# The second layer's mixture of experts, computed sparse: tokens sent to expert regions and handled in 39 tiles of 128 rows

### Which function is being tuned?

```python
def _L1_ffn_ref(hidden_states, router_w, gate_up_w, down_w, shared_gate_w, shared_up_w, shared_down_w):
    D, I, E, K = (256, 128, 8, 2)
    x = hidden_states.reshape(-1, D)
    T = x.shape[0]
    shared = jax.nn.silu(x @ shared_gate_w) * (x @ shared_up_w) @ shared_down_w
    logits = x @ router_w
    top_val, top_idx = jax.lax.top_k(logits, K)
    probs = jnp.zeros_like(logits).at[jnp.arange(T)[:, None], top_idx].set(jax.nn.sigmoid(top_val))
    xin = probs.T[:, :, None] * x[None]
    gu = jnp.einsum('etd,edf->etf', xin, gate_up_w)
    gate, up = jnp.split(gu, 2, axis=-1)
    h = jax.nn.silu(gate) * up
    expert_out = jnp.einsum('eti,eid->etd', h, down_w)
    combined = shared + expert_out.sum(axis=0)
    return combined
...
x = x + _L1_ffn_ref(_layernorm(x, axis=-1), ...)
```

### Which lines change?

The dense stage is replaced by a sparse one. While the shared expert is computed per batch, the router picks two experts per token, and the rank of each token among the chosen ones gives it a row in the region of its expert in device memory (8 regions of 2,176 rows). GpSimd scatters the rows there by indirect DMA, twice per batch. VectorE then plans 39 tiles of 128 rows: which expert each has and at which row it starts; 8 copies fill up the last tile of each region with zero rows. For each tile SyncE reads the start row into a register and loads 128 rows, TensorE reads the expert's number into a register and takes its weights, VectorE finds each row's probability and the place to send it back to, and GpSimd scatters the result to a second array in device memory. At the end both results of each token are loaded and added, and the output is stored. Left out of the diff: constants, buffers, the removed dense functions (shown above), the rest of the routing (in the manner of the first layer's), and the 11 small VectorE operations of the plan.

```diff
+REGION1 = NB * T + T
+TILES1 = NB * TOP1 + EX1 - 1
+ROWS1 = EX1 * REGION1 + (EX1 - 1) * T
+ROW1 = D + 3 * TOP1
...
+        t_xT = m_hT
+        t_y = m_hc
+        t_own = sb("t_own", [128, TOP1])
...
-        def mlp_tensor(pe, done):
...
+        def route_tensor(pe, done):
+            def step(n):
+                if live(n, 1):
+                    pe.wait_ge(l_hT_ready, n)
+                    await_count(pe, l_hid_ready, n - 2)
+                    for t in range(KT):
+                        mm = nc.tensor.matmul(bank[:, SGU[(n - 1) % 2], 0:2 * I1], l_hT[:, n - 1, t, :],
+                                              wgu[:, EX1, t, :], start=(t == 0), stop=(t == KT - 1))
+                    mm.then_inc(l_gu_in_psum, 1)
+                if live(n, 0):
+                    pe.wait_ge(l_h_ready, n + 1)
+                    await_count(pe, l_hT_ready, n)
+                    for t in range(KT):
+                        mm = nc.tensor.transpose(bank[:, 0, t * T:(t + 1) * T],
+                                                 rows[:, n, t * 128:(t + 1) * 128], ident)
+                    mm.then_inc(l_hT_in_psum, 1)
+                if live(n, 2):
+                    pe.wait_ge(l_hid_ready, n - 1)
+                    await_count(pe, l_hidT_ready, n - 2)
+                    nc.tensor.transpose(bank[:, 3, 0:T], l_hid[:, n % 2, 0:I1], ident).then_inc(l_hidT_in_psum, 1)
+                if live(n, 0):
+                    pe.wait_ge(l_hT_ready, n + 1)
+                    await_count(pe, l_prob_ready, n)
+                    for t in range(KT):
+                        mm = nc.tensor.matmul(bank[:, 1, 0:EX1], l_hT[:, n, t, :], l_wr[:, t, :],
+                                              start=(t == 0), stop=(t == KT - 1))
+                    mm.then_inc(l_logit_in_psum, 1)
+                if live(n, 2):
+                    pe.wait_ge(l_hidT_ready, n - 1)
+                    await_count(pe, x_ready, done + n - 2)
+                    nc.tensor.matmul(bank[:, 4, 0:D], l_hidT[:, 0, :], wdn[:, EX1, :],
+                                     start=True, stop=True).then_inc(l_out_in_psum, 1)
...
+        def plan_vector(dve):
...
+        def tile_tensor(pe):
+            expert = {}
+            pe.wait_ge(l_hid_ready, NB)
+            pe.wait_ge(l_hidT_ready, NB)
+            pe.wait_ge(l_hT_ready, NB)
+            pe.wait_ge(l_prob_ready, NB)
+            pe.wait_ge(l_plan_ready, 1)
+            for n in range(TILES1 + 3):
+                c = EX0 + n
+                if n < TILES1:
+                    pe.wait_ge(d_x_in[c % XBUF], 16 * (c // XBUF + 1))
+                    pe.wait_ge(d_xT_ready, c)
+                    for t in range(KT):
+                        mm = nc.tensor.transpose(bank[:, 7, t * T:(t + 1) * T],
+                                                 d_x[:, c % XBUF, t * 128:(t + 1) * 128], ident)
+                    mm.then_inc(d_xT_in_psum, 1)
+                if live(n, 1, TILES1):
+                    expert[n - 1] = pe.value_load(l_expert[0:1, n - 1:n], min_val=0, max_val=EX1)
+                    pe.wait_ge(d_xT_ready, c)
+                    pe.wait_ge(d_hid_ready, c - 2)
+                    for t in range(KT):
+                        mm = nc.tensor.matmul(
+                            bank[:, SGU[(c - 1) % 2], 0:2 * I1], t_xT[:, (c - 1) % 2, t, :],
+                            wgu[:, bass.ds(expert[n - 1], 1), t, :], start=(t == 0), stop=(t == KT - 1))
+                    mm.then_inc(d_gu_in_psum, 1)
+                if live(n, 2, TILES1):
+                    pe.wait_ge(d_hid_ready, c - 1)
+                    pe.wait_ge(d_hidT_ready, c - 2)
+                    nc.tensor.transpose(bank[:, 3, 0:T], l_hid[:, c % 2, 0:I1], ident).then_inc(d_hidT_in_psum, 1)
+                if live(n, 3, TILES1):
+                    pe.wait_ge(d_hidT_ready, c - 2)
+                    pe.wait_ge(d_y_ready, c - 4)
+                    nc.tensor.matmul(bank[:, (c - 3) % 2, 0:D], l_hidT[:, (c - 3) % 2, :],
+                                     wdn[:, bass.ds(expert.pop(n - 3), 1), :], start=True,
+                                     stop=True).then_inc(d_y_in_psum, 1)
+
+        def tile_scalar(act):
+            for n in range(TILES1 + 4):
+                c = EX0 + n
+                if n < TILES1:
+                    act.wait_ge(d_xT_in_psum, c + 1)
+                    act.wait_ge(d_gu_in_psum, c - 1)
+                    nc.scalar.copy(t_xT[:, c % 2].rearrange("p t c -> p (t c)"),
+                                   bank[:, 7, 0:D]).then_inc(d_xT_ready, 1)
+                if live(n, 2, TILES1):
+                    act.wait_ge(d_hidT_in_psum, c - 1)
+                    act.wait_ge(d_y_in_psum, c - 3)
+                    nc.scalar.copy(l_hidT[:, c % 2, :], bank[:, 3, 0:T]).then_inc(d_hidT_ready, 1)
+                if live(n, 1, TILES1):
+                    act.wait_ge(d_gu_in_psum, c)
+                    act.wait_ge(d_to_ready, c)
+                    act.wait_ge(d_hid_ready, c - 2)
+                    nc.scalar.activation(l_sig[:, (c - 1) % 2, 0:I1], bank[:, SGU[(c - 1) % 2], 0:I1],
+                                         ACT.Sigmoid, scale=t_w[:, (c - 1) % 4, 0:1]).then_inc(d_sig_ready, 1)
+                if live(n, 4, TILES1):
+                    act.wait_ge(d_y_in_psum, c - 3)
+                    act.wait_ge(y_stored[c % 2], 16 * ((c - 4) // 2))
+                    nc.scalar.copy(t_y[:, c % 2, :], bank[:, c % 2, 0:D]).then_inc(d_y_ready, 1)
+
+        def tile_vector(dve):
+            count = dve_chain
+
+            def own(n, c):
+
+                x = d_x[:, c % XBUF, :]
+                if n == 0:
+                    dve.wait_ge(l_plan_ready, 3)
+                dve.wait_ge(d_x_in[c % XBUF], 16 * (c // XBUF + 1))
+                dve.wait_ge(y_stored[c % 2], 16 * ((c - 4) // 2 + 1))
+                count.did(nc.vector.tensor_scalar(t_own[:, :], x[:, D + 2 * TOP1:ROW1], l_of[:, 0, n:n + 1],
+                                                  None, ALU.is_equal))
+                count.sync(dve)
+                count.did(nc.vector.tensor_tensor(
+                    t_picked[:, :, :], x[:, D:D + 2 * TOP1].rearrange("p (a k) -> p a k", a=2),
+                    t_own[:, :].unsqueeze(1).to_broadcast([128, 2, TOP1]), ALU.mult))
+                count.sync(dve)
+                count.did(nc.vector.tensor_reduce(t_w[:, c % 4, :], t_picked[:, :, :], AX.X, ALU.add))
+                count.sync(dve)
+                nc.vector.tensor_scalar(t_to[:, c % 4:c % 4 + 1], t_w[:, c % 4, 1:2], float(NOWHERE), None,
+                                        ALU.add).then_inc(d_to_ready, 1)
+
+            for n in range(TILES1 + 1):
+                c = EX0 + n
+                if n < TILES1:
+                    own(n, c)
+                if live(n, 1, TILES1):
+                    p1 = (c - 1) % 2
+                    prob = t_w[:, (c - 1) % 4, 0:1]
+                    dve.wait_ge(d_sig_ready, c)
+                    dve.wait_ge(d_hidT_in_psum, c - 2)
+                    count.did(nc.vector.scalar_tensor_tensor(
+                        l_sig[:, p1, 0:I1], bank[:, SGU[p1], 0:I1], prob, l_sig[:, p1, 0:I1], ALU.mult, ALU.mult))
+                    count.sync(dve)
+                    nc.vector.scalar_tensor_tensor(
+                        l_hid[:, p1, 0:I1], bank[:, SGU[p1], I1:2 * I1], prob, l_sig[:, p1, 0:I1],
+                        ALU.mult, ALU.mult).then_inc(d_hid_ready, 1)
+
+        def combine_vector(dve, done):
+            dve.wait_ge(x_ready, done)
+            for b in range(NB):
+                dve.wait_ge(ring_in[b % OBUF], 32 * EX0 // RING + 16 * (b // OBUF + 1))
+                for k in range(TOP1):
+                    if k:
+                        dve_chain.sync(dve)
+                    ins = nc.vector.tensor_tensor(x_sb[:, b, :], o_y[:, b % OBUF, k, :], x_sb[:, b, :], ALU.add)
+                    if k < TOP1 - 1:
+                        dve_chain.did(ins)
+                ins.then_inc(o_ready, 1)
+
+        def moe1_gpsimd(pool):
...
+            for b in range(NB):
+                if b % RG == 0:
+                    pool.wait_ge(l_slot_ready, b // RG + 1)
+                    pool.wait_ge(l_h_ready, b + RG)
+                for k in range(TOP1):
+                    pool.indirect_dma_start(
+                        out=xp1_dram, out_offset=bass.IndirectOffsetOnAxis(ap=l_slot[:, b, k:k + 1], axis=0),
+                        in_=rows[:, b, 0:ROW1], in_offset=None, bounds_check=ROWS1 - 1,
+                        oob_is_err=False).then_inc(l_sent, 16)
+            for n in range(TILES1):
+                pool.wait_ge(d_to_ready, EX0 + n + 1)
+                pool.wait_ge(d_y_ready, EX0 + n + 1)
+                pool.indirect_dma_start(
+                    out=back1_dram, out_offset=bass.IndirectOffsetOnAxis(ap=t_to[:, n % 4:n % 4 + 1], axis=0),
+                    in_=t_y[:, n % 2, :], in_offset=None, bounds_check=TOP1 * NB * T - 1,
```

(224 more changed lines are left out.)

124 lines of the change are left out of this document (40 added, 84 removed).

### What does the profiler show before the change?

The page is one execution under the profiler, slowest core; times in us unless marked ns, Lnnn a source line. Parts: engine busy times, 40 slices in busy tenths (PEclk is TensorE's granted clock), DMA queues, the critical chain, the costliest instruction groups (busy, mean ns, idle before and its releaser), DMA issues.

```text
span 1093.5 us, 21427 instructions
## 1 busy us (share of the span) xinstructions
PE 895.9 (82%) x7168; PEld 561.8 (51%) x7168; DVE 654.0 (60%) x2033; ACT 425.9 (39%) x1113; POOL 289.6 (26%) x464
## 2 busy tenths in 40 slices
PE   1899999869779997885077658786999799999998
PEld 0566666645445554453044335543555456666665
DVE  3788788655436543888066678884555245555544
ACT  1344444404335563220022313334888533333332
POOL 2000001134354541277633313232455200000000
PEclk9999999869889998997599866776999989999999
DMA  4000000014631140000057383201111000000000
GB/s 145 1 1 1 1 0 0 2 46 148 227 116 31 31 127 1 20 24 5 14 157 222 104 284 95 73 0 30 37 38 38 6 1 10 10 10 10 10 10 19
DMA packets 57446, 57.58 MB, mean 53 GB/s; under 512 B 8395, under 2 KB 53731, under 8 KB 57361
## 3 DMA queue, kind: packets, MB, share of 16 engines
q1 hardware_dynamic: 52752, 53.90, 15.7%
q0 software_dynamic: 4608, 2.58, 0.9%
HBM read 40.65 MB, written 24.63 MB: 60 GB/s over the span
## 4 chain that ended last, share of the span: by engine, by line
PE 53%; DVE 17%; issue 9%; DMA 8%; POOL 6%; ACT 3%; SPq 3%; DVEq 1%; POOLq 0%; ACTq 0%
PE bank L1718 12%; PE bank L735 9%; PE bank L1730 6%; PE bank L487 3%; PE bank L1022 3%; DMA c_ctx<-in_context 3%; PE bank L514 2%; PE bank L761 2%; PE bank L786 2%; DMA back_dram<-d_y,d_to 2%; DMA d_x<-xp_dram 2%; POOL xp_dram L1360 2%; POOL rstd L448 2%; PE bank L1041 2%; PE bank L1707 1%
## 5 line engine op out<-in xcount | busy, mean ns | idle before, releaser
L839 ACT ACTIVATE c_e<-bank 128x512 f32<-128x512 f32 x256 | 131.8, 601 | 102.4 <-PE bank L786 80.6
L1718 PE MATMUL bank<-wgu,h_all 128*128 128x512 f32 (+1 forms) x320 | 140.5, 563 | 0.0
L883 DVE TENSOR_REDUCE c_max<-bank 128x2 f32<-128x512 f32 x128 | 83.1, 683 | 78.4 <-PE bank L761 78.4
L448 POOL TENSOR_TENSOR rstd<-moments,minus_half 128x1 f32<-128x1 f32 x80 | 49.5, 619 | 237.6 <-DVE moments L442 237.6
L1822 DVE SCALAR_TENSOR_TENSOR m_sig<-bank,l_p,m_sig 128x128 f32<-128x128 f32 x144 | 44.7, 347 | 98.3 <-ACT m_sig L1777 98.3
L1777 ACT ACTIVATE m_sig<-bank,l_p 128x128 f32<-128x128 f32 x144 | 45.8, 364 | 102.2 <-PE bank L1718 101.7
L1360 POOL DMA_INDIRECT xp_dram<-rows,m_slot x64 | 63.1, 986 | 55.8 <-issue 53.9
L1730 PE MATMUL bank<-wdn,h_all 128*128 128x256 f32 x288 | 74.7, 379 | 0.0
L1718 PEld LDWEIGHTS bank<-wgu,h_all 128*128 128x128 f32 x320 | 55.6, 194 | 34.6 <-issue 32.7
L735 PE MATMUL bank<-c_e,c_vT 128*32 128x256 f32 x1024 | 69.4, 389 | 4.7 <-DVE c_att L871 4.5
L1730 PEld LDWEIGHTS bank<-wdn,h_all 128*128 128x128 f32 x288 | 54.6, 190 | 32.9 <-issue 28.7
(11 more groups left out here) (238 smaller groups left out, 1880.4 us busy)
## 6 DMA issues: line engine op xcount, KB each, us to landing
back_dram<-g_y SPq DMA_DIRECT2D x16, 512.0 KB, 4.5
wgu<-in_W_gu SPq DMA_DIRECT2D x32, 256.0 KB, 2.8
g_y<-back_dram SPq DMA_DIRECT2D x16, 512.0 KB, 4.1
c_ctx<-in_context SPq DMA_DIRECT2D x32, 128.0 KB, 2.3
c_vT_in<-in_contextT SPq DMA_DIRECT2D x32, 128.0 KB, 2.2
wdn<-in_W_down SPq DMA_DIRECT2D x32, 128.0 KB, 3.1
xp_dram<-g_y SPq DMA_DIRECT2D x5, 536.0 KB, 4.7
d_x<-xp_dram SPq DMA_DIRECT2D x32, 83.8 KB, 2.8
```

The lines of the kernel that those rows point to most:

```text
L448: nc.gpsimd.tensor_tensor(rstd[:, bass.ds(b, 1)], moments[:, b, 1:2], minus_half[:, 0:1], ALU.pow).then_inc(ready or rstd_ready, 1)
L839: nc.scalar.activation(c_e[:, b % 2, par, j, :], bank[:, banks[j], :], ACT.Exp, scale=scale).then_inc(cross["e_ready"], 1)
L883: nc.vector.tensor_reduce(c_max[:, t % 2, par, :, at:at + 1], bank[:, ring0(t, 8 * par + j), :].rearrange("p (a m) -> p a m", a=2), AX.X, ...
L1718: mm = nc.tensor.matmul(bank[:, 2 + par, 0:w], l_hT[:, (u - 2) % HBUF, t, :], wgu[:, 2 * i:2 * i + len(pair_experts(i)), t, :], start=(t = ...
```

### How long did it take before?

| what | value |
|---|---|
| median of 3 runs | 1096.52 us (1095.17 to 1100.96) |
| the profiled execution's own time | 1095.36 us |
| its span in the profile | 1093.5 us |
| TensorE matmul busy | 895.9 us, 82% of the span |
| VectorE busy | 654.0 us, 60% |
| ScalarE busy | 425.9 us, 39% |
| GpSimd busy | 289.6 us, 26% |
| mean granted TensorE clock | 0.908 |
| line 1718, gate and up matmuls of the dense stage | 140.5 us busy, 320 instructions |
| line 1730, down matmuls of the dense stage | 74.7 us busy, 288 instructions |
| line 1360, first layer's indirect scatters of 128 rows | 63.1 us busy, 64 instructions, 986 ns each |

### What did the forecast say?

The prediction took TensorE to bound the dense stage, about 221 us. In its place came 80 + 15 + 220 + 27 + 3 = 345 us in series, 124 us more: 1220 us, range 1180 to 1275.

### Did it help?

Slower: a run takes 10.6% more time than it did.

The changed kernel takes 1215.69 us (median of 4 runs, 1212.62 to 1219.63) against 1098.74 us for the kernel before in the runs beside it (1095.17 to 1103.15): a ratio of 1.106, 95% interval 1.102 to 1.110. The span of its profile is 1214.8 us.

What follows compares the result with a forecast made beforehand.

Steps and rivals of the forecast that it cites:

- the ring: Tile stage: closed loop of waits through VectorE, TensorE, ScalarE and a store, paid once per tile, about 5.5 us.
- the sigmoid's wait: Tile stage: ScalarE's sigmoid of tile c-1 waits for VectorE's probability work of tile c-1; no separate size given.
- What was removed: Second layer's dense expert stage, bound by TensorE: about 221 us with its ramp, all of which goes.
- Routing with the shared expert: Start of the new stage: estimated 80 us, from about 5 us a batch in the first layer's like stage.
- Plan, fills and the last scatters: Between routing and tiles: the plan, eight fills and the last scatters, about 15 us.
- The tiles: 39 tiles at about 5.5 us each, 215 us, with fill 220 us.
- the step from the engine that finishes the data to the start of GpSimd's issue: Tile stage: a hop, counted in one sum of 0.93 us with VectorE's probability work.
- The store: End of each tile's turn: 2.3 us, as no weights are loaded; at 3.8 us the kernel would be near 1280 us.
- Load back, add and store: End of the kernel: loading back 4 MB, adding and storing, overlapped by nothing, 27 us.
- The earlier stages: Before the expert stage: slots zeroed early add up to 3 us.
- the ring would be looser than read: Tile-stage rival: tiles at 2.4 us, routing 65 us, end near 1070 us; faster by over 0.5% got 3%.
- TensorE's register loads set the pace: Tile-stage rival from a follow-up's forecast: at 1 us a load, removing them gives about 1177 us; no chance given.

### Why was the prediction right, and which of its terms were wrong?

**The outcome and its main cause.** The forecast was 1220 us with a range of 1180 to 1275 us; measured were 1215.69 us, 117 us above the kernel before. The main cause is a ring in the tile stage in which every one of the 39 tiles waits for the round trip of a store to device memory. VectorE may not write tile c's return address until the store of tile c-4, which uses the same one of 4 slots, has landed; that store waits for a copy that stands on ScalarE behind the sigmoid of tile c-1; and the sigmoid waits for VectorE's work on tile c-1. So one turn is paid per tile, although tiles look four deep. With 8 slots in place of 4, and nothing else changed, the kernel took 1070.8 us: the ring costs 145 us, more than the whole loss, and without it the kernel is 28 us faster than the one with the dense stage (ratio 0.975, interval 0.969 to 0.981). With only ScalarE's copy moved ahead of the sigmoid it took 1112.2 us, 3.19 us a tile in place of 5.73, since a turn then spans two tiles. Both edits together took 1073.9 us.

**The way round the ring.** The forecast named the sigmoid's wait as a direct one, for the probability of tile c-1. The trace shows a longer way round, which the forecast's sum had in it without saying why: VectorE first finds the probability of tile c-1 and then multiplies for tile c-2, TensorE transposes that product, and ScalarE has to copy the transposed tile before it comes to the sigmoid of tile c-1. ScalarE waited 161.5 us in all for these transposes.

**What was removed.** The forecast took about 221 us for the dense stage. The traces give 222.2 us (871.3 to 1093.5). Right.

**Routing with the shared expert** was put at 80 us, from the first layer's like stage with allowance for VectorE's smaller share. It took 58 us. This term was too large by 22 us. It stretched the first layer's 5 us a batch, where VectorE was nearly full, over a stage that VectorE does not fill: from 880 to 920 us TensorE is the busiest (18.05 and 17.84 of each 20 us) and VectorE has 6.95 and 12.81. The forecast's own 4 us of TensorE a batch would have given 64 us over 16 batches; 3.7 were measured.

**Plan, fills and the last scatters** were put at 15 us and took 20 us (937.4 to 957.4). After the plan SyncE reads a register and issues a copy for each of the 8 regions, one every 1.3 us, while GpSimd issues the last scatters at one every 1.28 us. The copies end last: the eighth is issued at 951.85 us and lands 2.58 us later, and the first tile's load takes 2.12 us more from 955.17 us.

**The tiles** were put at 5.5 us each and 220 us in all; they took about 6.1 us each in the steady stretch and 232 us in all: 12.4 us to the first store, 213.0 us for 35 turns, and 7.0 us for the last three stores and the last landing. The turn's parts against the forecast: VectorE's own work and its two multiplications 1.47 us (about 1.5 forecast), on to ScalarE 0.46 (0.72), ScalarE 0.80 (0.75), store and release 2.41 (2.3). The mis-sized part is the step from the engine that finishes the data to the start of GpSimd's issue: 0.14 us were in the sum, 0.84 us were measured (copy ends at 1048.11 us, issue starts at 1048.95 us). I had read it from the first layer, where a GpSimd issue at 604.23 us was said to be released by the return address that was ready at 604.09 us. GpSimd waits there for two things, and the view names the one nearest in time. VectorE works out a tile's address two tiles ahead of its scaled result, so the address of that tile was long done; the scaled result had ended at 602.90 + 0.48 = 603.38 us, which gives 0.85 us, and the issue at 606.66 us starts 0.85 us after such an end too (605.34 + 0.47 = 605.81). The lines, from the timeline of the kernel before:

```profile
602.90 0.48 DVE L1440 TENSOR_SCALAR d_y<-bank,d_w 80x256 f32<-80x256 f32 x1 [0.59 <-DMA back_dram<-d_y,d_to]
...
603.94 0.15 DVE L1454 TENSOR_SCALAR d_to<-d_w 80x1 uint32<-80x1 f32 x1
...
605.34 0.47 DVE L1440 TENSOR_SCALAR d_y<-bank,d_w 80x256 f32<-80x256 f32 x1
...
606.66 0.91 POOL L1465 DMA_INDIRECT back_dram<-d_y,d_to  x1 [1.53 <-DVE d_to L1454]
```

The changed kernel, where the address is done far ahead and the copy alone releases the issue, settles it with 0.84 us.

**The store.** The forecast chose 2.3 us, near the 2.09 us that a store took without the weights' traffic and far from the 3.84 us with it. The stores of the changed kernel took 2.1 to 2.4 us with the DMA engines 14% busy. Right, and it mattered: 1.5 us more would have been 60 us over 39 tiles. With eight slots and the DMA engines 34% busy one store took 4.30 us, so the figure holds for the thin traffic of this ring and not beyond it. The Trainium skill, "DMA: Bandwidth & Descriptors", section "Anatomy of one DMA — SWDGE (gpsimd) path", gives a DMA on this path 2.0 us fixed and bytes / 436e3 us on top; an estimate from that for 128 KB is 2.3 us, and the 2.38 us of most stores in the changed kernel's trace agree. The 4.30 us with eight slots lie outside it.

**Load back, add and store** were put at 27 us and took 25 us, at 252 GB/s. Right.

**The earlier stages** were to cost up to 3 us more, for one more zeroing store. Against the kernel before, the stage starts 7.6 us later in the changed kernel's profile, and 1.6, 2.9, 6.8 and 10.2 us later in those of the four further kernels, whose code does the same up to there. Single profiles scatter too much to say what the zeroing costs.

**The sum.** 58 + 20 + 232 + 25 = 335 us stand against a forecast of 342 without the zeroing. The forecast had 22 us too much for routing and 2 for the end, 12 too little for the tiles and 5 for the plan. That the total fits to within 7 us is in part luck: the errors cancel.

**The rivals.** That the ring would be looser than read, with tiles at 2.4 us and a time near 1070 us, did not come about, but it describes the kernel that the change could have been: with the slots doubled it is 1.97 us a tile and 1070.8 us. That TensorE's register loads set the pace was tested: with constant expert numbers in their place, which leaves out the choice of the expert, the kernel took 1213.0 us, ratio 1.104 against 1.106, no difference.

**TensorE's work** is what the change was after, and only its transpose was left on the path, within the 0.46 us of a turn of 5.98. The granted clock was 0.59 between 1000 and 1100 us, mostly the lower level of 1.2 GHz, with TensorE waiting up to 4 us at a time for VectorE. When eight slots kept TensorE busy 89% of the time the clock stood at 1.00, 2.4 GHz, and the busy time fell from 3.4 to 1.7 us a tile. This fits the Trainium skill, "TensorE: Matmul & The Clock Gate", section "Part 1: The HAM clock gate", by which the default is throttled and activity lifts it. The two clocks alone are a factor of 1.7, the busy times one of 2.0; what makes up the rest was not looked into.

### What carries over to other kernels?

Count the depth of a pipeline along the slowest closed path, not by the number of buffers: follow each buffer's release back through the program order of every engine, and see how many tiles one turn spans. Here four address slots acted as one, because the copy that lets a slot go stands last in ScalarE's step, behind work for a tile three later; four more addresses a partition were worth 145 us. A time of busy work read in a stage that mostly waits is no floor for the stage without the waits (3.4 against 1.7 us a tile). When an engine waits for two semaphores, check the named releaser against the other one before taking a hop time from it.

### What did the runs show of the hardware that was not expected?

An indirect DMA on GpSimd started 0.84 us after the end of the instruction that released it, in the changed kernel's ring (0.71 us of it is what the chain calls "issue"), and 0.83 to 0.85 us after it in the other places looked at; between scatters that wait for nothing new, GpSimd starts one every 1.28 us (0.97 us busy, 0.30 us idle). In a ring that is a fixed price per turn, a seventh of it here.

Opening the ring brought 145 us, where a floor read from TensorE's busy time inside the ring had promised 86 to 106 us. That busy time, 3.4 us a tile, was read at a granted clock of 0.59; with the ring open it was 1.7 us at 1.00.

The landing time of a store was not a constant: 2.1 to 2.4 us with the DMA engines 14% busy in the ring, up to 4.30 us with eight slots, where they were 34% busy.
